# A fused token, attention and router kernel: the start is reordered over more queues, by head, and with narrower operands

## The chip, the cores and the metric

One core of a Trainium2 chip. The time is device microseconds of one execution; lower is better. The kernel is written engine by engine: TensorE (PE), VectorE (DVE), ScalarE (ACT), GpSimd (POOL) and SyncE (SP, which only issues DMAs) each run their own list of instructions in order, and meet through semaphores. All arithmetic is in float32.

## The reference

For each of 8 images (3 x 224 x 224) and its 77 text tokens:

```
patches  = 8x8 patches of the image            # 784 rows of 192
x2 = norm(patches) @ W1 + b1                   # 784 x 64
y  = norm(x2) @ Wp1 + bp1
tok = silu(norm(y)) @ Wp2 + bp2                # 784 tokens, three times over (q, k, tokens alike)
ids_n[i] = rolling hash of the last n bytes mod 1024, or 1024 if one of them is bad   # n = 3..20
text = sum over n of tables[n][ids_n] / 19     # 77 x 64, 18 gathers
h  = concat(tok, tok, tok, text)               # 2429 rows, of which 861 are distinct
u  = norm(h); n = norm(u)                      # two norms in a row
q, k, v = n @ W_qkv (8 heads of 32); gate = sigmoid(u @ W_gate + b)
h2 = h + u + (softmax(q k') v * gate) @ W_final + b_final
w  = norm(h2); route = w @ wr + br; the half with the largest route goes through gelu(w @ w1 + b1) @ w2 + b2
out = h2 + w + route * that, for the chosen rows # 8 x 2429 x 64
```

The three equal parts of the sequence are computed once and weighted (1.5 and 0.5) in the softmax and the values.

## The kernel before

`T` = 7: the 784 patches lie as 112 partitions x 7, the 861 distinct tokens as 123 partitions x 7. The work on one image is a body (`iteration`): 14 steps (`STEPS`), 7 key tiles for each of two groups of 4 heads, and in each step 4 heads: TensorE scores (L1516), VectorE row maximum (L1048), ScalarE exponential (L848), then TensorE `attend` (L1529). Between these, at fixed places of the list, stand the tokens of the next image (`NEXT_JOBS`), the second head group (`OWN_JOBS`) and the feed-forward part of the image before (`FFN_JOBS`). All of TensorE's results go through 3 PSUM slots, taken in the order of `BODIES`; a job waits until the last user of its slot has been evicted. Body 0 is "first", bodies 1 to 6 a loop, body 7 "last", then an epilogue.

The change is in the **prologue**, which makes image 0 ready for its first scores and part of image 1:

- SP (L389): 12 loads of image 0's patches (`load_patches`; one per offset and channel, each 28 x 8 short rows), 19 loads of token weights, 15 of other weights, image 1's patches once those of image 0 are normalised, the text rows, then `place_quad`: 32 DMAs that lay q and k of four heads out in the partitions that the scores want. Each score of head h waits for all 8 DMAs of that head (`placed[h]`), and these are issued in the order hi of q for all heads, hi of k, lo of q, lo of k. hi and lo are the two float parts in which q and k go in.
- POOL: all constants (L509 to L536; the last signals `consts_ready`), the scales of image 0's patch norm (`patch_scales`), then gathers of table rows (L544) between the norms of x and y (`finish_norm`, the scale and the product), the text sum in five halvings (L555), scales of image 1's patch norm, the two unit norms, the first half of image 1's gathers. `gather` starts when `ids_now` is there for all 18 sizes.
- ACT: `fill_rows` (zero and one rows under the operands, which are KP = 96 rows high: 64 of data, one of ones for the bias, 31 of zeros), `patch_norm` (L783), token weights, evictions of TensorE's slots.
- DVE: the hash (19 steps), statistics of image 0's patches in its middle, bulk passes over all 18 sizes (L1235, L1238), bias rows, centering of the weights (L1272), ids (L1245), statistics of x, y, image 1's patches, silu's product (L1026), statistics of u, the low parts of q and k (L358).
- PE: bias products, patch transposes (jobs P1, P2), id transposes (W7), embedding (P3, L1414), x transposes (A4), weight transposes, and so on to n (A9), q0, k0, v0 (L1407, L1503) and image 1's embedding (A3).

In the first body the chain goes on from A3's statistics (DVE at step 0) through POOL (x of image 1, the rest of its gathers, its text, the low parts, y of image 1).

## Time and profile before

| what | value |
|---|---|
| three runs | 1150.37, 1152.13, 1162.24 us; median 1152.13 |
| the profiled execution | 1158.89 us, its span 1156.7 us |
| busy: PE, DVE, ACT, POOL | 77%, 71%, 60%, 46% of the span |
| mean granted TensorE clock | 0.864 |
| chain that ended last | PE 38%, DVE 29%, issue 15%, ACT 9%, POOL 5% |
| DMA | 71.67 MB, mean 62 GB/s |

A busy share is an average over the span. The prologue is about a tenth of it, and there engines mostly wait for one another; what a change in it is worth is read from the chain of waits and the timeline of that stretch. Matmul ends are modelled; spans on POOL are rough. "Idle before, releaser" is the time an engine waited and what ended the wait.

### The profile page before, as it was taken

What the parts mean: (1) busy time and instruction counts of PE and PEld (TensorE: products, weight loads), DVE (VectorE), ACT (ScalarE), POOL (GpSimd) and SP (SyncE); (2) the same over time, 40 slices, a digit from 0 to 9 for tenths busy, and PEclk for the clock granted to TensorE, in tenths of its full rate; (3) what the DMA queues carried; (4) which work ended last, traced back from release to release, by engine and by line L of the source; (5) the groups of instructions that cost most, each with busy time, mean ns of one, the idle gap of its engine ahead of it and who ended that gap; (6) DMA issues with size and microseconds to landing.
All of it is one profiled execution on the core that took longest, in us unless ns stands there. A gap on an engine that the chain in (4) does not pass through costs nothing.

```text
span 1156.7 us, 16415 instructions
## 1 busy us (share of the span) xinstructions
PE 886.8 (77%) x4824; PEld 488.7 (42%) x4824; DVE 825.2 (71%) x1831; ACT 692.1 (60%) x1276; POOL 535.3 (46%) x549
## 2 busy tenths in 40 slices
PE   1555687888978797888878898788788887878654
PEld 0433343443544354444544345434454354435232
DVE  6212877879778978789677976878767976776724
ACT  4233668765846576666756586657756585665510
POOL 2663734365078613774087605872276606330230
PEclk9996889988979898888988898989978897898755
DMA  2205414330233213530235123420354023420000
GB/s 40 35 3 141 112 27 123 81 78 1 62 80 97 62 23 73 133 71 0 61 86 125 27 53 75 110 62 0 68 127 103 2 61 76 110 47 1 20 3 22
DMA packets 65080, 71.67 MB, mean 62 GB/s; under 512 B 44075, under 2 KB 48664, under 8 KB 65048
## 3 DMA queue, kind: packets, MB, share of 16 engines
q1 hardware_dynamic: 60152, 68.23, 24.7%
q0 software_dynamic: 4896, 3.05, 1.7%
q8 instruction: 15, 0.25, 0.1%
q14 instruction: 17, 0.14, 0.0%
HBM read 9.65 MB, written 4.97 MB: 13 GB/s over the span
## 4 chain that ended last, share of the span: by engine, by line
PE 38%; DVE 29%; issue 15%; ACT 9%; POOL 5%; SPq 1%; DMA 1%; DVEq 0%; ACTq 0%; POOLq 0%
DVE negmax L1048 16%; PE o_acc L1529 12%; PE slot L1516 8%; PE slot L1414 8%; ACT e_flat L848 4%; PE slot L1407 4%; PE slot L1401 3%; POOL rows_flat L544 2%; DVE s_txt L1059 2%; PE slot L1564 2%; DVE hi_q L1115 2%; SPq L389 1%; DVE tied L1132 1%; ACT rest_q L712 1%; DVE den L1065 1%
## 5 line engine op out<-in xcount | busy, mean ns | idle before, releaser
L848 ACT ACTIVATE e_flat<-slot,negmax 123x861 f32<-123x861 f32 x448 | 437.2, 977 | 321.9 <-DVE negmax L1048 317.1
L1048 DVE TENSOR_REDUCE negmax<-slot 123x1 f32<-123x861 f32 x448 | 465.6, 1048 | 181.6 <-PE slot L1516 168.6
L1516 PE MATMUL slot<-ks,qs 128*123 128x512 f32 (+1 forms) x896 | 313.2, 444 | 105.2 <-ACT e_flat L848 87.8
L1516 PEld LDWEIGHTS slot<-ks,qs 128*123 128x123 f32 x896 | 152.1, 205 | 257.6 <-ACT e_flat L848 147.3
L1529 PE MATMUL o_acc<-e_flat,vs 123*32 123x349 f32 (+1 forms) x1792 | 229.8, 639 | 8.8 <-DVE vs L1075 8.2
L544 POOL DMA_INDIRECT rows_flat<-in_L_txt_tables,ids_now x153 | 151.5, 990 | 73.1 <-issue 62.2
L632 POOL PARTITION_ALL_REDUCE edge<-edge x8 | 3.0, 377 | 261.2 <-issue 261.2
L1529 PEld LDWEIGHTS o_acc<-e_flat,vs 123*32 123x32 f32 x1792 | 53.2, 124 | 141.5 <-issue 127.5
L848 ACT ACTIVATION_READ_ACCUMULATOR e_flat<-slot,negmax 123x1 f32 x448 | 87.2, 195 | 0.0
L1407 PE MATMUL slot<-nT,wqkv 96*128 96x349 f32 (+1 forms) x128 | 57.2, 573 | 11.7 <-ACT e_flat L848 9.7
L1059 DVE TENSOR_REDUCE s_txt<-e_flat 123x4 f32<-123x308 f32 x112 | 52.1, 465 | 3.2 <-ACT e_flat L848 3.2
L1075 DVE TENSOR_TENSOR vs<-v,rden 123x128 f32<-123x128 f32 x112 | 48.7, 435 | 3.8
L1414 PE MATMUL slot<-w,pnT 96*112 96x64 f32 x252 | 44.2, 366 | 2.8 <-ACT e_flat L848 2.8
L1414 PEld LDWEIGHTS slot<-w,pnT 96*112 96x112 f32 x252 | 42.8, 277 | 6.7 <-ACT e_flat L848 6.6
L1065 DVE SCALAR_TENSOR_TENSOR den<-s_all,s_txt 123x4 f32<-123x4 f32 x112 | 41.0, 366 | 3.8
L1407 PE MATMUL slot<-wT,wh 96*128 96x512 f32 (+1 forms) x64 | 31.8, 630 | 11.1 <-ACT e_flat L848 10.2
L1407 PEld LDWEIGHTS slot<-nT,wqkv 96*128 96x128 f32 x128 | 23.9, 203 | 35.7 <-issue 17.4
L1401 PE MATMUL slot<-ident,x 112*64 112x112 f32 (+1 forms) x168 | 24.0, 290 | 19.1 <-POOL x L584 18.9
L358 POOL TENSOR_TENSOR lo_q<-rest_q,hi_q 128x861 f32<-128x861 f32 x15 | 30.3, 2020 | 13.3 <-ACT hi_q L712 12.7
L1407 PE MATMUL slot<-uT,wgate 96*128 96x512 f32 (+1 forms) x64 | 33.8, 662 | 1.5 <-ACT e_flat L848 1.5
L1414 PE MATMUL slot<-wp,x2T 96*112 96x64 f32 x224 | 27.3, 279 | 8.4 <-ACT e_flat L848 4.9
L783 ACT ACTIVATE pn_flat<-patches,neg_mean_rstd,rstd_p 112x192 f32<-112x192 f32 x63 | 30.7, 538 | 3.2 <-POOL neg_mean_rstd L576 3.1
(221 smaller groups left out, 1320.2 us busy)
## 6 DMA issues: line engine op xcount, KB each, us to landing
qs<-hi_q SPq DMA_DIRECT2D x128, 107.6 KB
ks<-hi_k SPq DMA_DIRECT2D x128, 107.6 KB
qs<-lo_q SPq DMA_DIRECT2D x128, 107.6 KB
ks<-lo_k SPq DMA_DIRECT2D x128, 107.6 KB
patches<-in_x SPq DMA_DIRECT2D x120, 49.0 KB
out<-o_c SPq DMA_DIRECT2D x16, 196.0 KB
rows_flat<-in_L_txt_tables,ids_now POOLq DMA_INDIRECT x153
out<-o_c SPq DMA_DIRECT2D x8, 215.2 KB
```

The lines of the kernel that those rows point to most:

```text
L544: pool.indirect_dma_start(out=rows[:, n, :], out_offset=None, in_=p["L0_txt_tables"].rearrange("n r d -> (n r) d"), in_offset=bass.Indirec ...
L783: ins = act.activation(pn[:, t, :].rearrange("p (f x) -> p f x", x=PS), patch_tile(t), ACT.Identity, scale=rstd["p"][0:PI, t:t + 1], bias= ...
L848: j.drain(act.activation(e[:, s % 2, h, :, :], j.tile[0:P, 0:NU].rearrange("p (t q) -> p t q", t=T), ACT.Exp, bias=negmax[:, s % 2, h:h + ...
L1048: dve.tensor_reduce(out=negmax[:, s % 2, h:h + 1], in_=j.tile[0:P, 0:NU], axis=AX.X, op=ALU.max, negate=True).then_inc(negmax_ready, 1)
L1059: chain(dve.tensor_reduce(out=s_txt[:, s % 2, :], in_=e[:, s % 2, :, :, PI:P], axis=AX.XY, op=ALU.add))
L1065: chain(dve.scalar_tensor_tensor(out=den[:, r, :], in0=s_all[:, r, :], scalar=1.5, in1=s_txt[:, r, :], op0=ALU.mult, op1=ALU.subtract))
L1075: dve.tensor_tensor(vs[:, r, :, :], v[g][:, t, :].rearrange("p (h d) -> p h d", h=HQ), rden[:, r, :].unsqueeze(2).to_broadcast([P, HQ, DH] ...
L1401: ins = pe.transpose(j.tile[0:cols, a:a + parts], src(t), ident[0:parts, 0:parts])
L1407: ins = pe.matmul(j.tile[0:rows_, a:z], weights, xT[:, a:z], start=True, stop=True)
L1414: ins = pe.matmul(j.tile[0:parts, t * D:t * D + D], xT[:, t * parts:(t + 1) * parts], weights, start=(i == 0), stop=(i == len(pairs) - 1))
L1516: ins = pe.matmul(j.tile[0:P, a:z], qs[g][:, h, t * P:(t + 1) * P], ks[g][:, h, a:z], start=True, stop=True)
L1529: ins = pe.matmul(o_acc[DH * h:DH * h + DH, a:z], vs[:, r, h, :], e[:, r, h, :, :].rearrange("p t q -> p (t q)")[:, a:z], start=(t == 0), ...
```

## The change

In the prologue:

- Six of image 0's patch loads are issued by ACT, ahead of all its other work; six by SP. The 12 loads of W1 and the first norm's weights get a semaphore of their own (`patch_weights_in`).
- POOL makes only `ones`, `ident`, `neg_half` and `table_start` first; the other constants go into `late_consts`, behind image 0's gathers. SP no longer waits for them; PE, ACT and DVE wait for `consts_ready` late. The six memsets of zero rows are gone.
- The operands are 65 rows high in place of 96 (in every body). Four zero fills on ACT are gone.
- The ids are found in two halves: sizes 0 to 7 before the patch statistics, with transposes W7 of their own, the rest behind the centering of the weights (W8). POOL gathers 8, then 4, then (behind x's scale) 6, then the constants, then y's scale.
- For image 0 the products of the norms of x, y and n are on DVE (`first_scaled`), POOL only finds the scales. The text sum is one strided reduction on DVE.
- Image 1's patch statistics stand behind the text sum and silu's product. n is transposed (A9) before u (A8); u's transposes stand behind the values. POOL finds n's scale before u's.
- Placing of the first four heads: ACT issues k of heads 0 and 1, SP q of 0, 1, 2, then k of 2, q of 3, k of 3; head by head, hi and lo together.
- ACT scales the token weights behind the evictions of P1 and P2; PE multiplies the bias products behind the patch transposes.

```diff
+FIRST = 8
-KP = 96                      # operands and weights sb(.., [KP, ..]) become [D + 1, ..]
-    "prologue": ["W5", "W6", "P1", "P2", "W7", "P3", "A4", "W1", "W2", "A5", "W3", "W4", "A6", "A7",
-                 "A1", "A2", "A8", "A9", "q0", "k0", "v0", "A3"],
+    "prologue": ["W7", "P1", "P2", "W5", "W6", "W8", "P3", "A4", "W1", "W2", "A5", "W3", "W4", "A6", "A7",
+                 "A1", "A2", "A9", "q0", "k0", "v0", "A8", "A3"],
...
+        def place_first(eng, name, heads):
+            for h in heads:
+                for part, ready, rows_ in ((hi, hi_ready, ROWS_OF[name][0]), (lo, lo_ready, ROWS_OF[name][1])):
+                    eng.wait_ge(ready[name], 1)
+                    place(eng, 0, name, h, part, rows_)
... SP
-            load_patches(0)
+            for q in range(QW // 2):
+                for c in range(C):
+                    patch_load(sp, 0, q, c)
...
-            sp.wait_ge(consts_ready, 1)
...
-                        place_quad(0, 0)
+                        place_first(sp, "q", (0, 1, 2))
+                        place_first(sp, "k", (2,))
+                        place_first(sp, "q", (3,))
+                        place_first(sp, "k", (3,))
... POOL
+            def first_rstd(k, parts):
+                find_rstd(k, 0, parts).then_inc(rstd_ready_of[k], 1)
...
             def prologue():
                 patch_scales(0)
-                gather(0, range(0, 8))
-                finish_norm("x", 0, x2, PI, x_normed)
-                gather(0, range(8, NS - 2))
-                finish_norm("y", 0, y2, PI, y_normed)
-                gather(0, range(NS - 2, NS))
-                sum_text(0)
+                first_gather(range(0, FIRST), ids_half_ready)
+                first_gather(range(FIRST, 12), ids_now_ready)
+                first_rstd("x", PI)
+                gather(0, range(12, NS))
+                late_consts()
+                first_rstd("y", PI)
                 patch_scales(1)
-                unit_norms(0)
+                unit_norm_first()
                 make_hub(0)
                 gather(1, range(0, NS // 2))
... ACT
-                act.wait_ge(consts_ready, 1)
+                act.wait_ge(ones_ready, 1)
...
             def prologue():
+                for q in range(QW // 2, QW):
+                    for c in range(C):
+                        patch_load(act, 0, q, c)
                 fill_rows()
                 patch_norm("prologue", 0, 0, range(T))
-                token_weights()
                 evict_patches("prologue", "P1", 0, 0)
                 evict_patches("prologue", "P2", 0, 1)
+                token_weights()
...
-                evict("prologue", "A8", 0, uT[0:D, :], D, P)
                 evict("prologue", "A9", 0, nT[0:D, :], D, P)
                 evict_query_key("prologue", 0, "q", 0, 0)
                 high_part("prologue", 0, "q", 0)
                 evict_query_key("prologue", 0, "k", 0, 0)
                 high_part("prologue", 0, "k", 0)
+                act.wait_ge(consts_ready, 1)
                 evict_values("prologue", 0, 0)
+                place_first(act, "k", (0, 1))
+                evict("prologue", "A8", 0, uT[0:D, :], D, P)
                 evict_embedded("prologue", "A3", 0)
... DVE
+                    if n + 1 == SIZES[FIRST]:
+                        finish_ids(0, FIRST)
                         patch_stats(0, range(T))
                         moments("p", 0, PI)
+                        text_ids("W7", 0, FIRST)
+                        chain.sync()
+                        dve.tensor_copy(ids_now[:, 0:FIRST], ids[:, 0:FIRST, 0]).then_inc(ids_half_ready, 1)
...
+            def first_scaled(k, parts, normed):
+                dve.wait_ge(rstd_ready_of[k], 1)
+                dve.tensor_tensor(x2[0:parts, :, :], x2[0:parts, :, :],
+                                  rstd[k][0:parts, :].unsqueeze(2).to_broadcast([parts, T, D]), ALU.mult).then_inc(normed, 1)
+            def sum_first_text():
+                dve.wait_ge(rows_in, 16 * NS)
+                chain(dve.tensor_reduce(out=text[:, :], in_=rows.rearrange("p n d -> p d n"), axis=AX.X, op=ALU.add))
+                chain.sync()
+                dve.tensor_scalar(text[:, :], text[:, :], 1.0 / (NS + 1), None, ALU.mult).then_inc(text_ready, 1)
             def prologue():
                 hash_text()
                 bias_rows()
                 center_token_weights()
-                text_ids()
-                Job("prologue", "W7", 0).wait_drained(dve)
-                pick_ids(0)
+                text_ids("W8", FIRST, NS)
+                ...
                 embedded_stats("x", "P3", 0)
                 moments("x", 0, PI)
+                first_scaled("x", PI, x_normed)
                 embedded_stats("y", "A5", 0)
                 moments("y", 0, PI)
+                first_scaled("y", PI, y_normed)
+                sum_first_text()
+                silu_product(0)
                 patch_stats(1, range(T))
                 moments("p", 1, PI)
-                silu_product(0)
                 u_stats("prologue", 0, 0)
-                u_center(0)
+                moments("u", 0, P)
+                ...                                   # centered into n2, copied to u
+                first_scaled("n", P, n_ready)
                 low_part(dve, "q", 0)
                 low_part(dve, "k", 0)
                 pick_ids(1)
... PE
             def prologue():
-                pe.wait_ge(consts_ready, 1)
+                pe.wait_ge(ident_ready, 1)
+                id_transposes("W7", 1, 0, FIRST)
+                patch_transposes("prologue", ("P1", "P2"), 0, 0)
+                beta_products()
+                id_transposes("W8", 2, FIRST, NS)
                 pe.wait_ge(rows_ready, 1)
-                beta_products()
-                patch_transposes("prologue", ("P1", "P2"), 0, 0)
-                id_transposes()
...
                 patch_transposes("prologue", ("A1", "A2"), 0, 1)
-                u_transposes("prologue", 0, 0)
                 n_transposes("prologue", 0, 0)
...
                 values("prologue", 0, 0)
+                u_transposes("prologue", 0, 0)
                 embed("prologue", ("A2", "A3"), 0)
```

## Rows read from the trace of the kernel before

**Rows 1.** timeline, placing and scores: start, duration (us), engine, line, operation, operands [idle]

```profile
87.22 5.07 SPq L389 DMA_DIRECT2D qs<-hi_q  x8
...
102.84 5.04 SPq L389 DMA_DIRECT2D ks<-lo_k  x8
...
105.97 3.38 PE L1516 MATMUL slot<-ks,qs 128*123 128x512 f32 x6 [14.24 <-DMA ks<-lo_k]
...
111.82 2.15 PE L1516 MATMUL slot<-ks,qs 128*123 128x512 f32 x4
```

**Rows 2.** timeline, start to 24 us

```profile
1.27 10.48 SPq L389 DMA_DIRECT2D patches<-in_x  x12
...
12.60 0.28 POOL L522 TENSOR_SCALAR_AFFINE_SELECT ident<-ident 128x128 f32<-128x128 f32 x1 [7.47 <-issue]
...
13.37 1.92 DVE L994 BATCH_NORM_STATS2 st_p<-patches 112x6 f32<-112x192 f32 x7 [4.96 <-DMA patches<-in_x]
...
15.58 0.85 ACT L712 ACTIVATE x2T<-zeros 32x784 f32<-32x784 f32 x1 [13.48 <-POOL ys L536]
...
18.40 0.30 POOL L576 TENSOR_SCALAR neg_mean_rstd<-ve_p 112x7 f32<-112x7 f32 x1
...
21.62 1.59 DVE L1238 TENSOR_TENSOR e_flat<-e_flat 8x1386 f32<-8x1386 f32 x1
...
23.15 3.18 ACT L783 ACTIVATE pn_flat<-patches,neg_mean_rstd,rstd_p 112x192 f32<-112x192 f32 x7
```

**Rows 3.** timeline, 26 to 40 us

```profile
26.23 0.57 ACT L735 ACTIVATE w<-w_raw,ln_gb 96x64 f32<-96x64 f32 x2
...
26.47 2.82 PE L1401 MATMUL slot<-ident,pn_flat 112*96 112x112 f32 x14 [1.72 <-ACT pn_flat L783]
...
28.24 0.24 DVE L1272 TENSOR_SCALAR wp<-wp,w_mean 65x64 f32<-65x64 f32 x1
...
29.33 0.88 ACT L712 ACTIVATE pnT<-slot 96x448 f32<-96x448 f32 x2 [0.43 <-PE slot L1401]
...
31.66 5.49 PE L1414 MATMUL slot<-w,pnT 96*112 96x64 f32 x28
...
38.82 0.58 DVE L1000 BATCH_NORM_AGGREGATE mv_x<-st_x 112x2 f32<-112x6 f32 x7
```

**Rows 4.** timeline, 42 to 60 us

```profile
42.83 0.97 POOL L544 DMA_INDIRECT rows_flat<-in_L_txt_tables,ids_now  x1 [0.30 <-issue]
...
45.82 0.93 POOL L584 TENSOR_TENSOR x<-x,rstd_x 112x448 f32<-112x448 f32 x1
...
54.31 0.58 DVE L1000 BATCH_NORM_AGGREGATE mv_y<-st_y 112x2 f32<-112x6 f32 x7
...
58.99 0.94 POOL L584 TENSOR_TENSOR x<-x,rstd_y 112x448 f32<-112x448 f32 x1
```

**Rows 5.** timeline, 63 to 82 us

```profile
63.75 0.97 DVE L1026 SCALAR_TENSOR_TENSOR x2T<-x2T,zT 64x784 f32<-64x784 f32 x1 [6.46 <-ACT x2T L800]
...
67.69 0.54 ACT L712 ACTIVATE h_all<-slot 112x448 f32<-112x448 f32 x1 [3.96 <-PE slot L1414]
...
72.71 0.63 DVE L1010 TENSOR_TENSOR x<-h_all,mv_u 123x448 f32<-123x448 f32 x1
...
81.06 0.94 ACT L712 ACTIVATE nT<-slot 64x492 f32<-64x492 f32 x2 [0.50 <-PE slot L1401]
```

**Rows 6.** POOL busy, 3.35 to 5.15 and 12.9 to 15.6 us: the sum

```profile
sum 4.50, POOL 3.39; mean POOL 1.70
```

**Rows 7.** 88 to 106 us: length, PE, PEld, DVE, ACT, POOL busy, clock, DMA share, GB/s

```profile
88.00:106.00 18.00, 3.76 (x39) 3.62 (x37) 1.42 (x3) 2.78 (x4) 8.86 (x9) 0.65 0.69 176
```

**Rows 8.** TensorE by form; then line 1407: length, PE, PEld, clock

```profile
L1414 PE MATMUL slot<-w,pnT 96*112 96x64 f32 x126 | 33.9, 368 | 2.8 <-ACT e_flat L848 2.8
L1414 PE MATMUL slot<-w,pnT 97*112 97x64 f32 x126 | 33.5, 365 | 0.0
...
0.00:1157.00 1157.00, 137.10 (x288) 56.24 (x288) 0.86 0.27 62
```

More of the change, by code:

```diff
@@ L247, in build @@
         rows_ready = sem("rows_ready")
+        text_summed = sem("text_summed")
         settled = sem("settled")
@@ L261, in build @@
         rstd_ready = sem("rstd_ready")
+        rstd_ready_of = {k: sem(f"rstd_ready_{k}") for k in "xyn"}
         silu_in_ready = sem("silu_in_ready")
@@ L379, in fold, with patch_load, place @@
             return eng_do(dst[:, 4 * parts:T * parts], tile[0:rows_, BANK:BANK + (T - 4) * parts])
+        def patch_load(eng, b, q, c):
+            eng.dma_start(patches[q:PI:QW, c, :, :],
+                          x[b, c].rearrange("(r y) (q w) -> q r y w", y=PS, q=QW)[q]).then_inc(patches_in, 16)
+        def place(eng, g, name, h, part, rows_):
+            dst = {"q": qs, "k": ks}[name][g]
+            for r in rows_:
+                eng.dma_start(dst[DH * r:DH * r + DH, h, 0:NU].bitcast(F32),
+                              part[name][DH * h:DH * h + DH, 0:NU].bitcast(F32)).then_inc(placed[h], 16)
+        ROWS_OF = {"q": ((0, 1), (2, 3)), "k": ((0, 2), (1, 3))}
+        def place_first(eng, name, heads):
[3 more added lines that the diff above has]
+                    place(eng, 0, name, h, part, rows_)
+        NTW0 = 12
         patch_tile = lambda t: patches[:, :, :, PS * t:PS * t + PS].rearrange("p c y x -> p (c y) x")
-        NTW, NW = 19, 15
+        NTW, NW = 7, 15
         block = ctx.enter_context(nc.Block())
@@ L535, in _, with late_consts, first_gather, fetch @@
             chain.sync()
-            pool.memset(ys[:, :, :], 0.0).then_inc(consts_ready, 1)
-            pool.wait_ge(consts_ready, 1)
+            pool.affine_select(out=ident[:, :], in_=ident[:, :], compare_op=ALU.not_equal, fill=1.0,
+                               base=0, pattern=[[-1, 128]], channel_multiplier=1).then_inc(ident_ready, 1)
+            def late_consts():
+                for g in range(2):
+                    step(pool.memset(ks[g][:, :, NU:NU + 1].bitcast(F32), 0.0))
+                step(pool.memset(before[:, :], 1.0))
+                step(pool.memset(images[:, :], 1.0))
+                step(pool.memset(v_weight[:, :], 1.5))
+                step(pool.memset(copies[:, :], 3.0))
+                step(pool.memset(zeros7[:, :], 0.0))
+                step(pool.affine_select(out=before[:, :], in_=before[:, :], compare_op=ALU.is_gt, fill=0.0,
+                                         base=0, pattern=[[1, P]], channel_multiplier=-1))
+                step(pool.affine_select(out=images[:, :], in_=images[:, :], compare_op=ALU.is_gt, fill=0.0,
+                                         base=PI, pattern=[[0, P]], channel_multiplier=-1))
+                step(pool.affine_select(out=v_weight[:, :], in_=v_weight[:, :], compare_op=ALU.is_gt, fill=0.5,
+                                         base=PI, pattern=[[0, 1]], channel_multiplier=-1))
+                step(pool.affine_select(out=copies[:, :], in_=copies[:, :], compare_op=ALU.is_gt, fill=1.0,
+                                         base=PI, pattern=[[0, 1]], channel_multiplier=-1))
+                pool.memset(ys[:, :, :], 0.0).then_inc(consts_ready, 1)
             def gather(b, sizes):
                 pool.wait_ge(ids_now_ready, b + 1)
+                fetch(sizes)
+            def first_gather(sizes, ready):
+                pool.wait_ge(ready, 1)
+                fetch(sizes)
+            def fetch(sizes):
                 settle(pool)
@@ L1424, in beta_products, with id_transposes @@
                 j.fill(ins)
+                pe.wait_ge(token_weights_in, 16 * NTW)
                 j = job("prologue", "W6", 0)
                 j.fill(pe.matmul(j.tile[0:1, 0:D], col[0:D, 1:2], wp1_raw[:, :], start=True, stop=True))
-            def id_transposes():
-                pe.wait_ge(ids_f_ready, 1)
-                j = job("prologue", "W7", 0)
-                for n in range(NS):
-                    ins = pe.transpose(j.tile[0:L, n * B:(n + 1) * B], ids_f[:, n, :], ident[0:B, 0:B])
+            def id_transposes(name, ready, a, z):
+                pe.wait_ge(ids_f_ready, ready)
+                j = job("prologue", name, 0)
+                for n in range(a, z):
+                    ins = pe.transpose(j.tile[0:L, (n - a) * B:(n - a + 1) * B], ids_f[:, n, :], ident[0:B, 0:B])
                 j.fill(ins)
```

135 lines of the change are left out of this document (68 added, 67 removed).

## The prediction

> **What bounds it now.** I read the chain of waits first, then the timeline of the stretch before the first scores, then busy time by stretch. The steady part (143 us on) is a mix of TensorE, VectorE and ScalarE on which this change has no work but the narrower operands, so the question is when the scores begin, and whether what follows keeps that lead. The first score starts at 105.97 after TensorE sat 14.24 us behind a placing DMA [rows 1]; the fourth head's starts at 111.82 [rows 1]. Behind that stand four serial stretches. (a) The patches: twelve loads issued one by one from 1.27, VectorE idle 4.96 us for them, then POOL's scales, ready at 18.70 (all rows give start and duration; I add the two for an end); ScalarE still fills constant rows, because it waited for POOL's last constant, and normalises only at 23.15 [rows 2]. (b) Transposes, id transposes, embedding: moments of x at 39.40 [rows 3]. (c) POOL gathers between the norms: x is ready at 46.75, although its moments stood at 39.40; y at 59.93, although its moments stood at 54.89 [rows 3, 4]. (d) Text, unit norms, nT (ready at 82.00), the projections, and 32 placing DMAs on SP's queue from 87.22 to 107.88 [rows 5, 1]. The chain of waits runs through ScalarE's fills, these gathers and SP's issues in just this order. In the first body it goes from the moments of x after the fourth head through POOL's gathers to y's transposes, a chain hung on that fourth score.
>
> **The change, part by part.** I keep a clock "before" and a clock "after".
>
> *Patches.* One load costs 10.48/12 = 0.87 us of the queue [rows 2]. Six on SP end near 6.5, six on ScalarE near 7.3 at the same cost (an issue on ScalarE has no row; see below). The last landed 13.37 − 11.75 = 1.6 us after its issue, so all are in by 9.0. VectorE stood free at 13.37 − 4.96 = 8.41; it now does the first eight sizes first: 8/18 of the 1.59 us pass [rows 2], 0.7, and about 0.4 for the mask pass, so 9.6. From the start of the statistics to POOL's last scale was 18.70 − 13.37 = 5.3 [rows 2]: scales at 14.95. Does POOL get there? Its first affine select came 7.47 us after the operation before it [rows 2]; that select now has some 1.4 us of memsets ahead of it. If the delay goes along it is done near 10.3, if it is fixed in time at 12.9; the latter costs 0.8 us, since the moments come at 12.1 (1.92 of statistics [rows 2], 0.58 of aggregation as x's [rows 3]). I take the former. ScalarE: nine fills took 15.58 to 23.15, 0.84 each [rows 2]; the five left, behind its loads and its table load, end near 13, hidden. Normalising takes 3.2 [rows 2]: 18.2 (before 26.3).
>
> *Embedding.* From the first patch transpose (26.47) to the second eviction (30.21) is 3.7 [rows 3]: 22.1. The scaling of the token weights now stands behind it on ScalarE: from 26.23 to the last centering at 28.48, 2.25 [rows 3], so 24.4. Their loads were in by 26.23 and go out six issues (5.2 us) earlier, so by 21.0 at the latest: covered by the evictions. The second id transposes wait for the second eviction too (they take its slot) and run beside the centering. The second half of the hashing with all bulk passes ran from 15.9 (13.37 + 2.5) to 23.21 [rows 2]; from 12.9 it ends by 20.2, hidden. Embedding to the moments of x was 39.40 − 31.66 = 7.7 [rows 3]: 32.2.
>
> *Gathers.* One is 0.97 + 0.30 = 1.27 us of POOL [rows 4]. The half ids exist by 13, so eight run from 15.2 to 25.6. The other ids come with 25.2, four more run to 30.8. Then POOL waits for x's moments at 32.2, where before they waited for POOL. The scale costs 1.9 to 2.0 (POOL's gather ended at 43.80, its product began at 45.82 [rows 4]). The product moves to VectorE: 0.93 on POOL [rows 4], 0.63 for a subtraction of such a tile on VectorE [rows 5], the nearest row, so 0.65. x at 34.9. x to the moments of y was 54.89 − 46.75 = 8.1 [rows 4]: 43.0. POOL first has six gathers (to 42.1) and then the moved constants. POOL's stretches with these take 4.50 us [rows 6], less the ident's and neg_half's memsets and the table starts, about 1.2: 3.3. So y's scale starts only at 45.4, 2.4 after its moments. This is what is late next; y at 48.1 (before 59.93).
>
> *Text.* The gathers land by about 45, so the sum on VectorE follows y's product. The strided reduction of 1152 elements per partition has no row; the nearest VectorE row is silu's product, 0.97 for 784 [rows 5], so 1.4, and 5 us if the stride costs three times that. The text must be placed (under 2.5 us) by the time the tokens are: y + 8.3 = 56.4, from 68.23 − 59.93 [rows 4, 5]. Slack about 6 us less the reduction: hidden at either bound.
>
> *n.* Image 1's patch statistics have moved behind silu's product, which ends y + 4.8 (64.72 − 59.93) [rows 4, 5], 52.9. Statistics to scales 5.3, then ScalarE 3.2, TensorE's fourteen transposes 2.9 [rows 2, 3]: 64.4. These stand ahead of the transposes of n on ScalarE and TensorE. The path of u (tokens 56.4, then statistics, moments, a power and a product of the sizes above, under 5 us) is done by 61.4, so the patches decide, not u, and the two moved products cost nothing. n's seven transposes 1.6 and nT 1.0: nT at 67.0 against 82.00 [rows 5]. **Term one: 15.0 us.**
>
> *Placing.* Call nT's time T. Before, hi of q was placed from T + 5.2, 32 issues of 0.646, the fourth head scored at T + 29.8. After, SP has 24: T + 5.2 + 15.5 = T + 20.7, and 1.9 to land (the 26th issue ended at 104.1, the score began at 105.97) [rows 1]: T + 22.6. ScalarE comes to its eight placings of k (heads 0 and 1) three evictions of about 1 us after hi of q, at T + 8.3, and issues until T + 13.5. Behind these issues on ScalarE are uT, x's eviction and the first exponentials; none is due before T + 14. Head 0 scores near T + 13 to 15, but heads 0 to 2 only wait for head 3, and POOL's chain hangs on head 3. **Term two: 7.2 us.** Contention: at one queue the DMA engines already were 0.69 busy at 176 GB/s [rows 7], so 255 at most; two queues ask for 350 for 5 us, a backlog of 2 us which the slower rest works off before head 3. I take 0, bound 2. An issue on ScalarE: nearest are SP's 0.63 and 0.87, and even at 1.3 ScalarE is done by T + 18.7, before SP.
>
> The Trainium skill (Perfetto Trace Analysis, "DMA Instruction — HWDGE") says that the block which generates descriptors is shared and locked for one sequencer at a time; no run here shows two queues. By it the second queue would bring little, as in the first rival. SBUF — State Buffer, "Who interferes with whom" of the same skill, adds that a two-port VectorE copy shuts GpSimd out of writing descriptors; that would stretch the early gathers, which now run beside hashing.
>
> Such a stretch is at most VectorE's hashing time beside them, 6 us; 1.4 of it is slack (30.8 to 32.2): bound 4.5.
>
> *65 rows for 96.* TensorE's operands of 97 rows last as long as those of 96, 365 and 368 ns [rows 8]; taken as nothing, per iteration and in the start. SP's removed wait for constants was over long before it came there.
>
> **Sum:** 22.2 us. The profiled execution took 1158.89 us (span 1156.7), so 1136.7 for it; the median of the three runs shown is 6.8 lower, 1152.13, so 1129.9, about 1130.
>
> **Rivals.**
> (1) *One generator for both queues.* Then twelve patch loads still end at 11.75 and the statistics start at 13.37, 3.7 later than above; 32 placings from T + 5.2 end at T + 25.9 and head 3 scores at T + 27.8, 5.2 later. Gain 13.3: 1139. Against: a patch load moves 224 short rows and costs 0.87, a placing 32 rows and costs 0.63 [rows 2, 1]; seven times the descriptors for 1.4 times the time, so most of an issue is not the making of descriptors. 12%.
> (2) *The lead is swallowed.* POOL's late constants, or the patch chain of image 1, lengthen further (stretched gathers, 4.5, on both x and y), or the first body's POOL chain waits on its own gathers: image 1's nine follow the low part of k, 11.5 us from about T + 9.6, while the moments of x come near T + 25, so 4 us of slack must go first. Gain 6 to 11: 1141 to 1146. 12%.
> (3) *Slower: the 65-row operands.* The place is every projection and embedding of all eight images. The projections alone hold 137.1 us of TensorE [rows 8]. If an odd row count cost a quarter more, and all of it fell on the chain, 34 us would be due against 22 gained: 1152 + 12 = 1164. It decides from 16% on. Rows 8 speak against it: 97 is odd as well. 4%.
> (4) *The clock.* TensorE ran at 0.65 of its clock in the stretch of the placing [rows 7], idle behind DMAs; with less idle it may keep 2.4 GHz for the first scores and hand back 1 to 3 us: 1127. 10%.
> (5) *It does not do what it says:* the first gathers don't start until all ids are there. Then POOL has twelve gathers from 25.4 to 40.7, x at 43.3: 8 us less, 1138. 3%.
>
> **From these the numbers.** Forecast 59%. Range: up to rival 1 and the edge of rival 2, 1141; down to rival 4 with the moments of y found sooner and a run-to-run spread of 2 us, 1123. A measurement of this kernel tells about 1% from no change, so faster means under 1140.6. Faster: forecast, rival 4, rival 5, most of rival 1, a little of rival 2, 0.84. Same: the rest of those, 0.12. Slower: 0.04.
>
> **What would show it.** First statistics of patches near 9.6 and no later than 10.5 (rival 1: 13.4); normalising from 15; embedding from 24.4; x scaled at 35 and POOL idle just before; y scaled at 48, with POOL's constants between its moments and its scale; nT at 67, its transposes right behind the patch transposes; the first score at about 81, the fourth head's at 89.6 (before 111.82), released by a placing of k; SP's issue still near 0.64 while ScalarE issues. After the fourth head every stretch as long as before. I am wrong if a placing issue costs more with two queues, if the gathers take over 1.4 us each, if the reduction takes over 5 us, or if projections get longer.

## The result, and the profile after

The changed kernel takes 1145.08 us (median of 20 runs, 1140.14 to 1158.23) against 1153.66 us for the kernel before (median of 20 on the same chip): a ratio of 0.9928, interval 0.9902 to 0.9954. That is 8.6 us less, where 22.2 us were forecast, and above the range of 1123 to 1141. Some executions of a kernel come out over 1.5% longer than its fastest one; every ratio and interval in this document leaves them out, while medians and mean clocks are over all runs. The forecast of 1129.9 started from 1152.13, a median of three, so 1.5 us of the distance to 1145.08 lies in that starting point. Its profiled execution took 1141.98 us (span 1140.5), 3.1 us under its median; that of before took 1158.89, 5.2 us over its own. So the two traces differ by 16.9 us, and the medians by 8.6: a reading of two traces alone would have hidden half of the miss.

First the start. The timeline of the kernel after (start, duration, engine, line, operation, operands, idle before and its releaser), whose rows answer to [rows 2 to 5] and, from 71.79 on, to [rows 1]:

```profile
9.53 1.90 DVE L1044 BATCH_NORM_STATS2 st_p<-patches 112x6 f32<-112x192 f32 x7
9.70 0.28 POOL L537 TENSOR_SCALAR_AFFINE_SELECT ident<-ident 128x128 f32<-128x128 f32 x1 [7.48 <-issue]
...
14.98 3.18 ACT L828 ACTIVATE pn_flat<-patches,neg_mean_rstd,rstd_p 112x192 f32<-112x192 f32 x7 [2.94 <-POOL neg_mean_rstd L605]
...
24.41 5.46 PE L1498 MATMUL slot<-w,pnT 96*112 96x64 f32 x28 [0.80 <-issue]
...
34.24 0.62 DVE L1338 TENSOR_TENSOR x<-x,rstd_x 112x448 f32<-112x448 f32 x1 [2.12 <-POOL rstd_x L597]
...
65.48 0.94 ACT L759 ACTIVATE nT<-slot 64x492 f32<-64x492 f32 x2 [0.56 <-PE slot L1485]
...
71.79 1.25 SPq L397 DMA_DIRECT2D qs<-hi_q  x2
...
75.87 1.28 ACTq L397 DMA_DIRECT2D ks<-hi_k  x2
...
78.67 1.63 ACTq L397 DMA_DIRECT2D ks<-hi_k  x2
...
81.09 1.72 SPq L397 DMA_DIRECT2D ks<-lo_k  x2
...
83.14 1.05 PE L1601 MATMUL slot<-ks,qs 128*123 128x512 f32 x2 [0.82 <-ACT x L759]
...
90.44 1.80 PE L1601 MATMUL slot<-ks,qs 128*123 128x512 f32 x4
...
93.30 0.27 POOL L595 TENSOR_SCALAR ve_x<-mv_x 112x7 f32<-112x7 f32 x1 [5.26 <-DVE mv_x L1050]
...
121.27 1.49 PE L1485 MATMUL slot<-ident,x 112*64 112x112 f32 x7 [6.23 <-POOL x L617]
```

The start came almost as forecast: nT's evictions begin at 65.48 (before 81.06), the fourth head scores at 90.44 (before 111.82, forecast 89.6), and POOL takes up the first body's moments at 93.30 (before 115.03): 21.7 us earlier. One thing came later than forecast, the first score, at 83.14 for about 81: its row names ScalarE's eviction of x, which stands behind ScalarE's placing issues. It cost nothing, since POOL's chain hangs on the fourth head. The transposes of y of the first body begin at 121.27, before at 142.61; that lead of 21 us is then carried for some 300 us. The first normalisations of heads (`og`) of the eight images stand at 23.3, 23.2, 25.4, 18.1, 16.3, 15.9, 17.0 and 11.9 us earlier than before. From the first `og` to the eighth, the kernel before takes 876.0 us and the kernel after 887.4. So the gain was made, and in part given back in the steady part. I compare one body of each kernel, the one in which most was lost (7.3 of the 11.4 us; its length of 135.3 is the longest of the kernel after, whose six others take 117.5 to 128.6, before's seven 117.5 to 129.7); windows from one image's first `og` to the next one's, columns as in [rows 7] (length, busy time of PE, weight load, DVE, ACT, POOL, then granted clock, DMA share, GB/s). The kernel before:

```profile
419.27:547.26 127.99, 105.95 (x594) 58.31 (x593) 101.72 (x218) 83.72 (x156) 67.11 (x63) 0.88 0.29 68
529.30:539.30 10.00, 9.20 (x43) 4.36 (x42) 9.11 (x27) 6.09 (x11) 6.18 (x6) 0.77 0.00 0
```

The kernel after, the same body, and two stretches of 10 us in it:

```profile
393.84:529.17 135.33, 117.95 (x596) 64.67 (x595) 102.03 (x218) 84.45 (x156) 67.29 (x63) 0.79 0.27 64
493.80:503.80 10.00, 9.32 (x42) 4.49 (x41) 9.79 (x9) 5.21 (x10) 9.66 (x6) 0.67 0.00 0
513.80:523.80 10.00, 10.00 (x40) 5.91 (x38) 5.54 (x9) 6.99 (x11) 2.25 (x2) 0.50 0.00 0
```

VectorE, ScalarE and POOL do the same work in the same busy time (101.72 and 102.03; 83.72 and 84.45; 67.11 and 67.29 us). TensorE does the same number of matmuls and is busy 12 us longer, at a clock of 0.79 for 0.88, and the body is 7.3 us longer. At 513.80 the granted clock is 0.50, which is the lower level of 1.2 GHz, for all of 10 us. The timeline of after in this stretch shows what TensorE does there, besides scores and output products: projections whose operands are 65 rows high, 0.76 us each in the first two rows.

```profile
493.18 3.02 PE L1491 MATMUL slot<-wT,wh 65*128 65x512 f32 x4 [1.59 <-ACT e_flat L893]
...
512.49 3.07 PE L1491 MATMUL slot<-uT,wgate 65*128 65x512 f32 x4
...
516.80 3.19 PE L1588 MATMUL slot<-wqkv,nT 65*123 65x128 f32 x14
```

Are the 65-row matmuls dearer as such? The view by source line gives minimum, median and maximum ns of the same matmul (then first and last start). Before:

```profile
L1407 PE MATMUL slot<-nT,wqkv x128: 455/590/1221, 82.1 to 988.9; 96*128 96x512 f32 x64, 96*128 96x349 f32 x64
```

After:

```profile
L1491 PE MATMUL slot<-nT,wqkv x128: 455/592/1192, 66.7 to 970.7; 65*128 65x512 f32 x64, 65*128 65x349 f32 x64
```

They are not. Minimum and median are the same; what moves is how often the slow level stands, and it is felt by matmuls that the change did not touch. The same output product, 123 rows in both kernels, first before, then after (groups by form: total us, mean ns):

```profile
L1529 PE MATMUL o_acc<-e_flat,vs 123*32 123x512 f32 x896 | 150.0, 748 | 8.8 <-DVE vs L1075 8.2 <-DVE og L1081 0.4
```

```profile
L1614 PE MATMUL o_acc<-e_flat,vs 123*32 123x512 f32 x896 | 154.0, 767 | 6.4 <-DVE vs L1125 5.8 <-DVE og L1131 0.4
```

The Trainium skill (TensorE: Matmul & The Clock Gate, Part 1) says that a monitor sets the gate by how busy TensorE has been recently. The fall to 0.50 at 493.4 does not contradict it, for TensorE had idled just before (1.59 us ahead of the row at 493.18):

```profile
488.84:493.84 5.00, 3.13 (x19) 1.35 (x12) 4.90 (x20) 4.18 (x8) 2.31 (x5) 0.96 0.47 108
```

What follows is harder to square with it: from 503.84 to 523.84 the clock is 0.50 throughout, with TensorE busy 4.49 to 5.00 of every 5 us. Part of that share is the effect of the low clock, as each matmul lasts longer. But the share of busy time alone does not account for what is seen here. The measurement decides, and the experiments ask what else does.

### The profile page after: what moved, and what is told of

It is laid out like the page before. It is cut to its first block, busy times and chain, and to the rows that moved or that the text cites. A ratio compares the mean times of both kernels' runs of the same rounds, so it can differ in the third digit from the quotient of the medians.

```text
span 1140.5 us, 16405 instructions
## 1 busy us (share of the span) xinstructions
PE 910.4 (80%) x4824; PEld 504.0 (44%) x4824; DVE 825.9 (72%) x1842; ACT 689.9 (60%) x1272; POOL 528.1 (46%) x535
## 4 chain that ended last, share of the span: by engine, by line
PE 44%; DVE 29%; issue 13%; ACT 9%; POOL 4%; ACTq 1%; DMA 1%; DVEq 0%; POOLq 0%
DVE negmax L1098 16%; PE o_acc L1614 14%; PE slot L1601 9%; PE slot L1498 9%; PE slot L1491 5%; ACT e_flat L893 4%; PE slot L1485 3%; PE slot L1649 2%; DVE s_txt L1109 2%; DVE hi_q L1165 1%; POOL rows_flat L573 1%; DVE tied L1182 1%; ACT pn_flat L828 1%; PE slot L1588 1%; ACT v L880 1%
## 5 line engine op out<-in xcount | busy, mean ns | idle before, releaser
L1601 PE MATMUL slot<-ks,qs 128*123 128x512 f32 (+1 forms) x896 | 317.4, 451 | 80.8 <-ACT e_flat L893 74.9
L1601 PEld LDWEIGHTS slot<-ks,qs 128*123 128x123 f32 x896 | 156.3, 210 | 234.6 <-ACT e_flat L893 133.1
L1614 PE MATMUL o_acc<-e_flat,vs 123*32 123x349 f32 (+1 forms) x1792 | 236.3, 655 | 6.4 <-DVE vs L1125 5.8
L1491 PE MATMUL slot<-nT,wqkv 65*128 65x349 f32 (+1 forms) x128 | 60.2, 599 | 11.3 <-ACT e_flat L893 9.4
L1125 DVE TENSOR_TENSOR vs<-v,rden 123x128 f32<-123x128 f32 x112 | 48.1, 430 | 3.8
L1498 PE MATMUL slot<-w,pnT 96*112 96x64 f32 x252 | 46.7, 380 | 3.6 <-ACT e_flat L893 2.8
L1491 PE MATMUL slot<-wT,wh 65*128 65x512 f32 (+1 forms) x64 | 34.0, 668 | 10.7 <-ACT e_flat L893 9.8
L1491 PEld LDWEIGHTS slot<-nT,wqkv 65*128 65x128 f32 x128 | 25.1, 211 | 35.2 <-issue 19.8
L1115 DVE SCALAR_TENSOR_TENSOR den<-s_all,s_txt 123x4 f32<-123x4 f32 x112 | 37.7, 337 | 3.8
L1485 PE MATMUL slot<-ident,x 112*64 112x112 f32 (+1 forms) x168 | 25.4, 302 | 16.1 <-DVE x L1338 9.4
L1491 PE MATMUL slot<-uT,wgate 65*128 65x512 f32 (+1 forms) x64 | 36.3, 703 | 1.2 <-ACT e_flat L893 1.2
L1498 PE MATMUL slot<-wp,x2T 65*112 65x64 f32 x224 | 28.3, 286 | 10.0 <-ACT e_flat L893 6.5
```

The lines of the kernel that those rows point to most:

```text
L1115: chain(dve.scalar_tensor_tensor(out=den[:, r, :], in0=s_all[:, r, :], scalar=1.5, in1=s_txt[:, r, :], op0=ALU.mult, op1=ALU.subtract))
L1125: dve.tensor_tensor(vs[:, r, :, :], v[g][:, t, :].rearrange("p (h d) -> p h d", h=HQ), rden[:, r, :].unsqueeze(2).to_broadcast([P, HQ, DH] ...
L1485: ins = pe.transpose(j.tile[0:cols, a:a + parts], src(t), ident[0:parts, 0:parts])
L1491: ins = pe.matmul(j.tile[0:rows_, a:z], weights, xT[:, a:z], start=True, stop=True)
L1498: ins = pe.matmul(j.tile[0:parts, t * D:t * D + D], xT[:, t * parts:(t + 1) * parts], weights, start=(i == 0), stop=(i == len(pairs) - 1))
L1601: ins = pe.matmul(j.tile[0:P, a:z], qs[g][:, h, t * P:(t + 1) * P], ks[g][:, h, a:z], start=True, stop=True)
```

## The experiments

Theory H ("height"): the loss is the height of the operands that the matmuls read; fewer rows let the granted clock fall, at unchanged durations at each level. Rivals: R1, the shift in time of the start brings bodies into other phases (the clock falls whatever the height); R2, the height of the tiles or the fills, not of what is read; R3, the steady part is as it was and the rest is noise between runs. The expectations call H theory N, R1 theories A and S, and R2 rival L. "Rest" below is the time from POOL's first step on the first body's moments (93.30 above) to the end of the span: 1041.7 us before, 1047.2 after, by the profiled executions. The clock given is the mean over all runs of a kernel: 0.838 for the kernel after in its 20 runs, 0.867 to 0.869 for the kernel before, on the three chips of the experiments.

**The height put back, and taken away alone.** Three kernels on one chip: the kernel after once more; the same with 96 rows; and the kernel before with nothing changed but 65 rows.

```diff
# after_kp96
+KP = 96                              # excerpt; wp1 wp2 wqkv wgate wroute wh x2T uT nT wT: [KP, ..]
+            pool.wait_ge(ident_ready, 1)          # POOL, behind ident
+            for tile in (wp1, wp2, wqkv, wgate, wroute, wh):
+                step(pool.memset(tile[D:KP, :], 0.0))
+            pool.sem_inc(zeros_ready)             # SP, ACT and DVE wait for it late
+                for tile, n in ((x2T, NI), (uT, NU), (nT, NU), (wT, NU)):    # ACT
+                    chain(copy(tile[D:KP, :], zero1[D:KP, 0:1].to_broadcast([KP - D, n])))
# before_kp65, in the kernel before
-KP = 96
+KP = 65                              # and the zero memsets and zero fills left out
```

> The changed kernel once more, beside the two below. In its trace the lead of the start (21.7 us at the fourth head's moments) shrank to 16.2 us at the end, and the medians differ by only 8.6. Theory N (narrow operands): the 65-row operands lower the clock that TensorE is granted in the bodies. Theory A (alignment): the body is the same, and what is lost is the luck of where the clock falls. Theory S (start): what enters the first body earlier is given back inside it. All three expect about 1145 here, 8 to 9 us under before.

> The changed kernel with operands of 96 rows as before (six zero memsets on POOL behind the ident select, four zero fills on ScalarE; the patches are normalised about 0.5 us later). Theory N: the lead is kept, 1132 to 1136, mean clock 0.86. Theories A and S: 1145, clock 0.84 as in the changed kernel.

> The kernel before with operands of 65 rows and nothing else changed (the six zero memsets and four zero fills are gone, which brings the normalising of the patches 3.5 us forward). Theory N: a lower clock, 1158 to 1162, although the start is shorter. Theories A and S: about 1150, 3 to 4 us under before, clock as before.

Measured, beside 1153.91 us for the kernel before: after_again 1139.63 (ratio 0.9869, 0.9809 to 0.993; clock 0.844); after_kp96 1133.61 (0.9811, 0.9763 to 0.9859; clock 0.863); before_kp65 1161.95 as the median of its 12 runs (1145.92 to 1179.04; clock 0.851). The ratio of before_kp65, 1.001 (0.9961 to 1.006), is over the six of its runs that are under 1161 us; their median is 1154.2 and their mean clock 0.870, that of the kernel before. So by the ratio the narrower operands cost the kernel before nothing, although H expected 1158 to 1162, and only the median of all twelve has the loss: this kernel supports H by the one count and speaks against it by the other. The kernel after came out better here than in the section above (14.3 us under before, for 8.6; 1145 was expected), with intervals that just overlap, so the size of the loss is known only roughly. In the profiled executions the rest was 1044.1, 1041.7 and 1048.3 (the last in one of the long runs). After_kp96 starts the first body at 95.80, 2.5 us later than the kernel after above and 3.9 later than after_again (its fills and memsets are back), and yet is 6.0 us faster; the two intervals still overlap. With 96 rows the whole gain on before is 20.3 us, of which 19.2 (115.03 − 95.80) is the start: the change without its narrower operands keeps the lead that its start makes. This speaks for H against R1, but does not settle it.

**More rows.** If H holds, 128 rows should gain on 96. One chip; the kernel before at 1154.47.

```diff
# after_k128, against after_kp96
-KP = 96
+KP = 128
# after_k128_late, besides: POOL makes the late constants behind y's scale
-                late_consts()
                 first_rstd("y", PI)
+                pool.wait_ge(rstd_ready_of["y"], 1)
+                late_consts()
```

> The changed kernel with operands of 128 rows (one row of ones, 63 of zeros). Theory N, now that 96 rows gave 1133.6 and clock 0.86 against 1139.6 and 0.84 for 65 rows on one chip: the clock rises again, to about 0.88, and the time falls to 1124 to 1131. Rival (it is the odd number 65 that costs, not how few rows there are): as with 96 rows, 1132 to 1136.

> As after_k128, and POOL's late constants stand behind the scale of y. By the sum they hold y up by 2.4 us, and nothing else waits for them before 60 us: y's scale 2 to 3 us earlier in the trace, nT too, the time 2 us below after_k128 (less than the runs can tell). Rival: the path through image 1's patches takes it back, nT unchanged.

After_k128: 1122.94 us, 0.9727 (0.9683 to 0.9772), clock 0.881, rest 1019.2. After_k128_late: 1117.02 us, 0.9688 (0.9636 to 0.974), clock 0.884, rest 1025.4 (expected 1124 to 1131, and 2 us less). Zero rows that add nothing to any result left after_k128 10.7 us under after_kp96, though on another chip and with intervals that touch. The rival on record for it, that the odd number 65 costs and not the few rows, would have left it at 1132 to 1136. The body of after_k128 that answers to the two above (its seven take 114.1 to 127.6), and 10 us in its part with the projections:

```profile
394.59:518.15 123.56, 100.42 (x594) 56.59 (x593) 100.44 (x218) 83.49 (x156) 67.07 (x63) 0.93 0.30 70
504.60:514.60 10.00, 8.68 (x53) 4.89 (x51) 8.60 (x14) 7.54 (x13) 5.81 (x5) 1.00 0.00 0
```

The same number of matmuls (594, 596, 594), TensorE busy for 100.42 us where it was 105.95 with 96 rows and 117.95 with 65, and the body is 123.56, 127.99 and 135.33 us long. The output product answers again, at 686 ns for 748 and 767:

```profile
L1628 PE MATMUL o_acc<-e_flat,vs 123*32 123x512 f32 x896 | 136.8, 686 | 7.4 <-DVE vs L1138 6.8 <-DVE og L1144 0.4
```

The late constants did what the prediction had said of them. They no longer stand between y's moments and its scale: y's product begins at 44.91 for 47.0, nT's eviction at 62.91 for 65.19, 2.3 us earlier, and the first body at 91.27 for 94.75.

**The rows that are read, and the other start.** One chip; the kernel before at 1154.86. The first kernel keeps after_kp96's tiles, fills and zeros, but its matmuls read rows 0 to 64 alone. The second is the kernel before with 128 rows.

```diff
# kp96_short_matmuls, against after_kp96; all operands of KP rows alike
-                project(job(body, f"{k}{g}", c), 128, wqkv[:, a:a + 128], nT)
+                project(job(body, f"{k}{g}", c), 128, wqkv[0:D + 1, a:a + 128], nT)
...
-                    ins = pe.matmul(j.tile[0:rows_, a:z], weights, xT[:, a:z], start=True, stop=True)
+                    ins = pe.matmul(j.tile[0:rows_, a:z], weights, xT[0:D + 1, a:z], start=True, stop=True)
# before_k128, against the kernel before
-KP = 96
+KP = 128
```

> The changed kernel with tiles of 96 rows and all fills, memsets and waits of the 96-row version, but the matmuls read only rows 0 to 64 of them. Theory N says it is the rows that the matmuls take in: 1139 to 1145 and clock 0.84, as the 65-row kernel. Rival L (the height of the tiles, where they lie, or the fills in the start decide): 1133 and clock 0.86, as the 96-row kernel.

> The kernel before with operands of 128 rows in place of 96, nothing else. Theory N: clock 0.88 and 8 to 12 us under before, 1142 to 1146, with no step of the start any earlier. Rival (the rows help only beside the new start): no difference.

Kp96_short_matmuls: 1149.51 us, 0.9947 (0.9892 to 1.0002), clock 0.828, rest 1053.0. Its interval lies clear of after_kp96's (0.9763 to 0.9859; another chip, each against the kernel before on its own), though the two kernels differ in nothing but the rows read: R2 falls. The loss is larger than expected (1139 to 1145). Before_k128: 1139.17 us, 0.9887 (0.985 to 0.9923), clock 0.879, rest 1024.6, with the old start and its first body at 113.35: the gain from height is there without any shift, so R1 falls, and 15.7 us between medians on one chip, with the interval of the ratio clear of 1, is no noise (R3); 8 to 12 were expected. The window from 240 to 1000 us, which holds nothing but steady bodies, puts the heights in order. First the pair on one start, the kernel before and then before_k128:

```profile
240.00:1000.00 760.00, 631.95 (x3515) 345.04 (x3515) 599.13 (x1273) 498.09 (x921) 385.22 (x361) 0.87 0.29 67
240.00:1000.00 760.00, 617.17 (x3538) 340.47 (x3537) 607.33 (x1275) 500.44 (x928) 392.42 (x362) 0.91 0.30 69
```

Then the new start. Kp96_short_matmuls (65 rows read):

```profile
240.00:1000.00 760.00, 645.65 (x3468) 354.56 (x3469) 591.48 (x1247) 490.85 (x908) 375.88 (x354) 0.84 0.28 66
```

After_kp96 (96 rows):

```profile
240.00:1000.00 760.00, 629.16 (x3493) 344.98 (x3492) 598.46 (x1252) 494.04 (x914) 381.04 (x352) 0.88 0.29 67
```

After_k128 (128 rows):

```profile
240.00:1000.00 760.00, 619.93 (x3574) 342.24 (x3576) 609.00 (x1274) 504.08 (x934) 390.80 (x358) 0.91 0.29 68
```

In the same 760 us more matmuls get done (3468, 3493, 3574) in less busy time, as the clock goes from 0.84 over 0.88 to 0.91. The clock and the busy time are the firmer gauges: the count of the kernel after (65 rows, clock 0.85) is 3505 and that of after_k128_late (0.91) 3523, as it also depends on where in a body the window begins. Over all kernels the clock there is 0.84 to 0.86 with 65 rows, 0.87 to 0.89 with 96 and 0.91 with 128. And minimum and median of the projections are the same in both, kp96_short_matmuls first, after_kp96 second:

```profile
L1505 PE MATMUL slot<-nT,wqkv x128: 454/592/1191, 66.4 to 977.0; 65*128 65x512 f32 x64, 65*128 65x349 f32 x64
```

```profile
L1505 PE MATMUL slot<-nT,wqkv x128: 455/592/1190, 67.3 to 970.8; 96*128 96x512 f32 x64, 96*128 96x349 f32 x64
```

The rest of each profiled execution falls in three groups by the height, whatever the start and the placing are: 65 rows 1044.1 to 1053.0 (four kernels, one of them before_kp65 in a long run), 96 rows 1032.0 to 1041.7 (five), 128 rows 1019.2 to 1025.4 (four). The time from the first `og` to the eighth parts them more clearly: 884.2 to 888.1, 871.1 to 878.6, and 859.5 to 867.1 us.

**Does it go on?** The patch embedding reads 96 and 97 rows; here it reads 128 as well, zeros in the rest.

```diff
# excerpt; VectorE sets zeros in rows FC to 127 of both tiles
-        w1 = sb("w1", [FC + 1, 2, D])
+        w1 = sb("w1", [128, 2, D])
-        pnT = sb("pnT", [FC + 1, 2, NI])
+        pnT = sb("pnT", [128, 2, NI])
-                token_major(job(body, names[1], c), PI, [(pnT[0:FC, 0, :], w1[0:FC, 0, :]), (pnT[:, 1, :], w1[:, 1, :])])
+                token_major(job(body, names[1], c), PI, [(pnT[:, 0, :], w1[:, 0, :]), (pnT[:, 1, :], w1[:, 1, :])])
```

> As after_k128_late, and the patch embedding's operands, 96 and 97 rows, are 128 too (zero rows set by VectorE in a gap; the row of ones moves there). Theory N: the clock rises a little more, 0.885 to 0.895, and the time falls by 1 to 5 us under the 1117.0 of after_k128_late. Rival: this group was high enough already, no change.

1121.01 us, 0.9722 (0.9684 to 0.976), clock 0.887, rest 1023.6: no gain that can be told from after_k128_late's 0.9688 (0.9636 to 0.974). Short matmuls of 64 columns are not where the clock is lost, or the projections had given all there was.

**The placing, part by part,** with 96 rows and on the chip of after_k128.

```diff
# kp96_old_placing: SP; and no place_first on ACT
-                        place_first(sp, "q", (0, 1, 2))
-                        place_first(sp, "k", (2,))
-                        place_first(sp, "q", (3,))
-                        place_first(sp, "k", (3,))
+                        place_quad(0, 0)
# kp96_one_queue: SP, head by head, in place of the same four lines; and no place_first on ACT
+                        for h in range(HQ):
+                            place_first(sp, "q", (h,))
+                            place_first(sp, "k", (h,))
```

> The changed kernel with 96 rows and the placing as before: all 32 issues on SP, hi of q for all heads, hi of k, lo of q, lo of k. My sum: the fourth head scores at nT + 29.8 in place of nT + 23, 7 us later, and the time is 5 to 7 us above that with 96 rows (1139 to 1141). Rival (heads 0 to 2 early are worth something of their own): more than that, up to 10 us.

> The changed kernel with 96 rows, placing head by head but all on SP: 32 issues of 0.64 from nT + 5.2, so the fourth head at nT + 27.7, 4 to 5 us after that with two queues, heads 0 to 2 before it. Time 1137 to 1139. Rival (one generator for both queues): no later than with two queues, since the issues would not overlap there either.

Kp96_old_placing: 1137.42 us (expected 1139 to 1141), 0.9875 (0.9813 to 0.9937). Kp96_one_queue: 1138.16 us, 0.9843 (0.9784 to 0.9903). By medians of runs they can't be told apart from each other or from after_kp96; the timelines tell them apart. First score and POOL's step on the first body's moments, the old placing first, then one queue by head:

```profile
88.94 2.08 PE L1611 MATMUL slot<-ks,qs 128*123 128x512 f32 x4 [14.31 <-DMA ks<-lo_k]
...
98.00 0.27 POOL L601 TENSOR_SCALAR ve_x<-mv_x 112x7 f32<-112x7 f32 x1 [12.81 <-DVE mv_x L1059]
```

```profile
77.64 0.66 PE L1613 MATMUL slot<-ks,qs 128*123 128x512 f32 x2 [3.01 <-DMA ks<-lo_k]
...
96.22 0.27 POOL L603 TENSOR_SCALAR ve_x<-mv_x 112x7 f32<-112x7 f32 x1 [11.01 <-DVE mv_x L1061]
```

From SP's first placing issue (70.11, 70.12, and 72.41 in after_kp96) to POOL's step it takes 27.9 us as of old, 26.1 with one queue by head, and 23.4 with two queues. In the kernel after it takes 21.5: its 24 issues on SP last 16.4 us for the 17.6 of after_kp96, and the rest is in the landing; why they are quicker isn't shown. Order by head is worth 1.8 us there, the second queue 2.7. The first score of one_queue comes at 77.64 for 83.17; 2.3 of these 5.5 us lie ahead of the first issue. With two queues it waits at the end for ScalarE's eviction of x, behind ScalarE's issues, as in this row of after_kp96:

```profile
83.17 1.05 PE L1615 MATMUL slot<-ks,qs 128*123 128x512 f32 x2 [4.55 <-ACT x L768]
```

The earlier first score buys nothing, as POOL hangs on the fourth head.

**The patches from one queue,** with 96 rows, in one execution.

```diff
-            for q in range(QW // 2):       # SP: all twelve, none on ACT
+            for q in range(QW):
```

> The changed kernel with 96 rows, all twelve patch loads of image 0 on SP. A look at the start: by my sum the statistics of the patches begin at 13.4 in place of 9.5 and normalising 3.8 us later (near 19.2), and nT moves by as much. Rival (hidden by the hashing or by the weights): nT moves by less than 2 us.

```profile
1.26 10.49 SPq L393 DMA_DIRECT2D patches<-in_x  x12
...
13.33 1.92 DVE L1054 BATCH_NORM_STATS2 st_p<-patches 112x6 f32<-112x192 f32 x7 [3.73 <-DMA patches<-in_x]
```

The statistics start 3.8 us later than with two queues (13.33 for 9.53), nT 3.2 us later (69.34 for 66.10; 3.8 were expected), POOL's step on the first body only 1.9 later (97.69 for 95.80): between nT and the scores TensorE's projections ran at the higher clock level in this execution and at the lower one in that of after_kp96. Its one time, 1131.69 us, says nothing by itself.

## Why the prediction was wrong, step by step

- **Patches: right.** Statistics forecast at 9.6, measured 9.53; normalising 15.0, measured 14.98. The open choice on POOL's first affine select came out as taken: it starts 7.48 us behind the operation before it, as 7.47 of old [rows 2], so the delay goes along with its predecessor. Alone, the second queue is worth 3.8 us at the statistics and 3.2 at nT.
- **Embedding and gathers: right.** Embedding forecast 24.4, measured 24.41; x scaled 34.9, measured 34.86; y 48.1, measured 47.93. The wait for POOL's late constants, named as what is late next, was there and worth 2.3 us at nT.
- **Text and n: right.** The text reduction took 2.09 us, within the bounds of 1.4 and 5. nT ready forecast at 67.0, measured 66.42 (65.48 + 0.94). Term one was forecast at 15.0 and measured 15.6.
- **Placing: nearly.** From SP's first issue to POOL's step 21.5 us for 27.8 before, a gain of 6.3 where 7.2 was forecast. What is missing is in the issues: SP's 24 take 16.4 us (71.79 to 88.22) for the 15.5 forecast, single pairs up to 1.72 us where two of SP's 5.04/8 [rows 1] are 1.26. The text said I would be wrong if an issue costs more with two queues. That is only half borne out: in kp96_one_queue the 32 issues by head, all on SP, take 22.0 us, 0.69 each for 0.68 of SP's 24 here, and one pair there takes 2.23 with no second queue at work. In after_kp96 an SP issue takes 0.73 on average, in the 128-row kernels on the new start 0.80 to 0.81. So some of the slowing belongs to the order by head, and what the second queue adds isn't separated. The whole miss is 1 us, not the 5.2 of rival 1. The Trainium skill (Perfetto Trace Analysis, "DMA Instruction — HWDGE") says that the generator of descriptors is shared and locked; the traces do not show what would follow from one generator, since six and six patch loads end at 6.71 where twelve on one queue end at 11.75; a load takes 0.91 us on SP and 0.96 on ScalarE for 0.87 alone.
- **The start as a whole** was forecast at 22.2 us and measured 21.7 at POOL's step on the first body.
- **"65 rows for 96 … taken as nothing": the step that failed.** The reason given, that matmuls of 97 and 96 rows last equally long, is true. For 65 rows no row stood there, and they too turned out no dearer (455/592 ns for 455/590). It answered the wrong question: a matmul's duration at a given clock is one thing, the clock that the chip grants is another. 21.7 us were gained and 8.6 arrived, so 13.1 is what this step cost on that pair of medians, and 8.8 on the pair of the second chip (after_again, where POOL's step came 23.1 us earlier and 14.3 arrived). The direct pairs give 6.0 (after_again against after_kp96, with the start 3.9 us in favour of 65 rows) and 15.9 (kp96_short_matmuls against after_kp96, on two chips); before_kp65 gives 8.0 by all its runs and nothing by its ratio. So 6 to 16 us on the new start, on the old one open, and nothing else of this size was found.
- **The rivals.** Rival 3 had the right place and the wrong mechanism: the steady part got slower by the 65-row operands, but through the clock and not through dearer forms, so it stayed under the 22 us from which it would have decided. Rival 4 looked for the clock in the start alone. Rival 2 (lead swallowed, 1141 to 1146) names the number that came out, but by a mechanism that the trace rules out: after nT and in the first bodies the lead was whole. The chance of 0.84 for faster by over 1% was too high because all but one of the mishaps that I priced were in the first 145 us of 1157, while a form used in all eight bodies stood in the sum at a flat zero, with dearer matmuls at 4% as its only risk.

What stays open: why fewer rows bring a lower granted clock isn't shown, only that they do: in the pair on the new start with everything else kept, and from 96 to 128 rows on the kernel before. Nor is it shown why before_kp65 loses clock in half of its runs only, or whether rows of data would do what rows of zeros did. Which of the projections it hangs on isn't separated. Within the 20 runs of the kernel after the mean clock (0.809 to 0.862) goes only weakly with the time (correlation −0.2), so the mean over the whole span is a rough gauge; between heights it orders every kernel, before_kp65 only by all its twelve runs.

**The best version** is after_k128_late, 1117.02 us, ratio 0.9688 (0.9636 to 0.974): the start of the change, 128 rows in place of 65, constants behind y's scale. Its ratio lies clear of that of the kernel after, 0.9928 (0.9902 to 0.9954), and the gain over after_k128 is less than the runs can tell.

## What to carry to other kernels

Before you make an operand smaller because its duration does not depend on it, ask what else may: here the granted clock of TensorE does, and going from 96 to 128 rows with zeros was worth 11 to 16 us of 1150. An edit that touches every iteration needs a bound from both sides even where the nearest rows say zero. A chain priced row by row, stretch by stretch, could be forecast here to within a microsecond up to the fourth score, and the last check is then whether what follows keeps the lead: compare busy time, count and clock of one steady body before comparing totals.

## What the runs showed of the hardware that I had not expected

- The granted clock depends on the rows that matmuls read: means over runs of 0.828 to 0.844 with 65 rows on the new start (three kernels), 0.859 to 0.868 with 96 (three; before 0.867 to 0.869), 0.879 to 0.887 with 128 (four), with the same columns and number of matmuls in a body. With 65 rows on the old start it is 0.851 over twelve runs, but 0.870 over the six shorter ones.
- A granted clock of 0.50 stood through 10 us in which the profile has TensorE busy without a gap (its matmul ends are modelled).
- Placing DMAs issued head by head take longer in the mean than those issued part by part (0.69 for 0.65 us on one queue), and single pairs far longer (up to 2.5 us with two queues issuing, 2.23 with one). Two queues together are still faster than one, by 2.7 us at the fourth head.
